# Local attention: a pair of units becomes two head slots of all four row groups

### What does this kernel compute?

```python
def local_attention(q, k, v, window):          # window = 64; q, k, v: (B, 16 heads, N, 8)
    scale = 1.0 / np.sqrt(D)
    scores = jnp.einsum('bhqd,bhkd->bhqk', q, k) * scale
    rows = jnp.arange(N)[:, None]
    cols = jnp.arange(N)[None, :]
    mask = (cols <= rows) & (cols > rows - window)
    scores = jnp.where(mask[None, None], scores, -1e+30)
    probs = jax.nn.softmax(scores, axis=-1)
    return jnp.einsum('bhqk,bhkd->bhqd', probs, v)
# x: 2 sequences of 1024 tokens, model width 128, all float32
```

### Which lines change?

The scores of a pair are two head slots for all four row groups, where they were four head slots for two row groups. Row group g writes bank g, columns 0 to 255, so each pair uses all four banks. The values of a pair write four column groups of 32 partitions in turn. A unit is now two row groups by two head slots, and VectorE does both units' masks and then both maxima.

```diff
             def scores(v):
-                j, g = divmod(2 * v, 4)
+                j, half = divmod(v, 2)
-                if v >= 2:
-                    e.wait_ge(c_add, 2 * v - 2)
+                if v >= 1:
+                    e.wait_ge(c_add, 2 * v)
...
-                for hh in range(4):
-                    for i in range(2):
-                        r = slice(32 * (g + i), 32 * (g + i) + 32)
+                for x in range(2):
+                    for g in range(4):
+                        r = slice(32 * g, 32 * g + 32)
                         for c in range(2):
                             t0 = (j % 4) * P + CH * c
-                            m = e.matmul(PS[CH * c:CH * c + CH, (2 * v + i) % 4, hh * P:(hh + 1) * P],
-                                         qbd[(j // 4) % 2][r, hh, t0:t0 + CH],
+                            m = e.matmul(PS[CH * c:CH * c + CH, g, x * P:(x + 1) * P],
+                                         qbd[(j // 4) % 2][r, 2 * half + x, t0:t0 + CH],
...
-                        if hh == 3:
-                            m.then_inc(c_S, 1)
+                m.then_inc(c_S, 2)

             def values(u):
-                j, g = divmod(u, 4)
+                j, first = divmod(u, 4)
...
-                for hh in range(4):
+                for x in range(2):
                     for c in range(SC):
-                        for i in range(2):
-                            o = (4 * c + hh) * DE
-                            m = e.matmul(PS[32 * (g + i):32 * (g + i) + 32, 6 + j % 2, o:o + DE],
-                                         probT[(u + i) % 4][:, hh * P + CQ * c:hh * P + CQ * c + CQ],
-                                         v9l[:, 2 * j + c // 2, 4 * (g + i) + hh, :], ...)
+                        for g in range(4):
+                            h = first + x
+                            o, k = (4 * c + h) * DE, 2 * (g % 2) + x
+                            m = e.matmul(PS[32 * g:32 * g + 32, 6 + j % 2, o:o + DE],
+                                         probT[(u + g // 2) % 4][:, k * P + CQ * c:k * P + CQ * c + CQ],
+                                         v9l[:, 2 * j + c // 2, 4 * g + h, :], ...)

             def masked(u):
-                e.wait_ge(c_S, u + 1)
+                i = u % 2
+                e.wait_ge(c_S, u - i + 2)
...
-                                PS[:, u % 4, :].rearrange("p (h k) -> p h k", h=4),
+                                PS[:, 2 * i:2 * i + 2, 0:2 * P].rearrange("p g (h k) -> p g h k", h=2),
...
-            masked(0)
-            for u in range(NU):
-                if u + 1 < NU:
-                    masked(u + 1)
+            for u in range(0, NU, 2):
+                masked(u)
+                masked(u + 1)
                 maxima(u)
+                maxima(u + 1)
...
                 if j == 0:
-                    e.wait_ge(c_add, NU - 2)
+                    e.wait_ge(c_add, NU)
```

More of the change, by code:

```diff
@@ L373, in values @@
             def values(u):
-                j, g = divmod(u, 4)
+                j, first = divmod(u, 4)
                 e.wait_ge(c_PT, u + 2)
-                if g == 0 and j >= 2:
+                if first == 0 and j >= 2:
                     e.wait_ge(c_loc, j - 1)
@@ L380, in values @@
                     e.wait_ge(b_w5, 2)
-                for hh in range(4):
+                for x in range(2):
                     for c in range(SC):
-                        for i in range(2):
-                            o = (4 * c + hh) * DE
-                            m = e.matmul(PS[32 * (g + i):32 * (g + i) + 32, 6 + j % 2, o:o + DE],
-                                         probT[(u + i) % 4][:, hh * P + CQ * c:hh * P + CQ * c + CQ],
-                                         v9l[:, 2 * j + c // 2, 4 * (g + i) + hh, :], start=True, stop=True, skip_group_check=True)
+                        for g in range(4):
[3 more added lines that the diff above has]
+                                         probT[(u + g // 2) % 4][:, k * P + CQ * c:k * P + CQ * c + CQ],
+                                         v9l[:, 2 * j + c // 2, 4 * g + h, :], start=True, stop=True, skip_group_check=True)
                 m.then_inc(c_O, 2)
@@ L425, in masked @@
                 c0 = 2 * (u // 4) % NC1
-                e.wait_ge(c_S, u + 1)
+                i = u % 2
+                e.wait_ge(c_S, u - i + 2)
                 if u >= NPB:
                     e.wait_ge(c_T, u - NPB + 1)
-                e.tensor_tensor(prob[u % NPB].rearrange("p (h k) -> p h k", h=4),
-                                PS[:, u % 4, :].rearrange("p (h k) -> p h k", h=4),
-                                cst("nmask0" if c0 == 0 else "nmask").rearrange("p (o k) -> p o k", o=1).to_broadcast([P, 4, P]),
-                                ALU.add).then_inc(c_add, 1)
+                e.tensor_tensor(prob[u % NPB].rearrange("p (g h k) -> p g h k", g=2, h=2),
+                                PS[:, 2 * i:2 * i + 2, 0:2 * P].rearrange("p g (h k) -> p g h k", h=2),
+                                cst("nmask0" if c0 == 0 else "nmask").rearrange("p (g h k) -> p g h k", g=1, h=1)
+                                .to_broadcast([P, 2, 2, P]), ALU.add).then_inc(c_add, 1)
             def maxima(u):
```

### What did one profiled run look like?

One profiled execution on the slowest core, in us unless ns is written; L12 is line 12 of the kernel. 1 busy time (PEld: TensorE's weight loads), 2 busy tenths in 40 slices (PEclk: granted clock), 3 DMA queues, 4 the chain that ended last, 5 costly groups with the idle time before them and its releaser, 6 DMA issues.

```text
span 814.3 us, 29042 instructions
## 1 busy us (share of the span) xinstructions
PE 513.2 (63%) x12692; PEld 380.7 (47%) x12692; DVE 605.3 (74%) x1198; ACT 334.9 (41%) x851; POOL 404.0 (50%) x431
## 2 busy tenths in 40 slices
PE   4899999888797788888888998551000000001867
PEld 3688888666565565655554655540000000001755
DVE  5478888378788677775765325899999999998686
ACT  3656667432333222231321113656554545442234
POOL 4469976545647434351100121047887787787100
PEclk9989999899999989998978999865555555555588
DMA  6100000000000000000000300000000000000001
GB/s 199 21 10 17 18 12 12 14 5 4 18 5 5 16 4 5 5 4 4 1 0 25 81 0 1 3 1 0 0 0 0 0 1 0 0 0 1 2 0 52
DMA packets 11967, 11.19 MB, mean 14 GB/s; under 512 B 5424, under 2 KB 9520, under 8 KB 11712
## 3 DMA queue, kind: packets, MB, share of 16 engines
q1 hardware_dynamic: 11840, 9.33, 4.6%
HBM read 6.15 MB, written 1.08 MB: 9 GB/s over the span
## 4 chain that ended last, share of the span: by engine, by line
PE 49%; DVE 22%; issue 18%; POOL 6%; ACT 4%; DMA 1%; SPq 0%; DVEq 0%; POOLq 0%
PE PS L634 5%; PE PS L541 4%; PE PS L356 4%; PE PS L385 4%; PE PS L370 3%; PE PS L664 3%; PE PS L855 3%; PE PS L617 3%; PE PS L650 2%; PE PS L868 2%; DVE arena L597 2%; PE PS L545 2%; DVE arena L1405 2%; DVE arena L1413 2%; PE PS L314 2%
## 5 line engine op out<-in xcount | busy, mean ns | idle before, releaser
L1072 PE MATMUL PS<-arena 64*64 64x8 f32 x112 | 8.4, 256 | 196.3 <-DVE arena L1457 192.3
L1189 ACT ACTIVATE arena<-arena 128x128 f32<-128x128 f32 x256 | 81.8, 390 | 94.3 <-DVE arena L1413 94.3
L1072 PEld LDWEIGHTS PS<-arena 64*64 64x64 f32 x112 | 7.1, 213 | 199.0 <-DVE arena L1425 193.9
L1275 POOL TENSOR_TENSOR arena<-arena 128x1024 f32<-128x1024 f32 x32 | 75.1, 2348 | 41.8 <-DVE arena L1413 41.8
L744 DVE TENSOR_TENSOR arena<-PS,tri 128x512 f32<-128x512 f32 x80 | 54.8, 686 | 49.7 <-PE PS L634 49.3
L455 POOL TENSOR_TENSOR arena<-arena 128x512 f32<-128x512 f32 x64 | 66.2, 1040 | 32.1 <-DVE arena L438 31.9
L590 POOL TENSOR_TENSOR arena<-arena,quart 128x1024 f32<-128x1024 f32 x32 | 64.2, 2016 | 9.7 <-ACT arena L569 9.7
L814 POOL TENSOR_TENSOR arena<-arena 128x256 f32<-128x256 f32 x16 | 11.7, 731 | 113.4 <-DVE arena L768 113.4
L564 ACT ACTIVATE arena<-PS 128x256 f32<-128x256 f32 (+1 forms) x48 | 16.7, 349 | 107.1 <-PE PS L541 107.1
L429 DVE TENSOR_TENSOR arena<-PS,C 128x512 f32<-128x512 f32 x64 | 43.8, 686 | 19.3 <-PE PS L356 19.3
L634 PE MATMUL PS<-arena 32*32 32x128 f32 x2560 | 50.0, 287 | 11.4 <-DVE arena L744 7.9
(11 more groups left out here) (253 smaller groups left out, 1458.7 us busy)
## 6 DMA issues: line engine op xcount, KB each, us to landing
W<-wpack SPq DMA_DIRECT2D x1, 2532.5 KB, 11.1
arena<-arena SPq DMA_DIRECT2D x128, 16.0 KB
arena<-carry_in SPq DMA_DIRECT2D x4, 512.0 KB, 7.7
X<-x SPq DMA_DIRECT2D x4, 256.0 KB, 3.4
out<-X SPq DMA_DIRECT2D x4, 256.0 KB, 2.3
C<-cpack SPq DMA_DIRECT2D x1, 273.0 KB, 5.5
wkv<-wkT SPq DMA_DIRECT2D x2, 32.0 KB, 10.5
wkv<-wvT SPq DMA_DIRECT2D x2, 32.0 KB, 6.6
```

The costliest lines, as they stand in the source:

```text
L1189: e.activation(Ra[:, cols], Rs[(t - 1) % 4][:, cols], ACT.Copy, scale=alp[:, t, h:h + 1]).then_inc(l_Ra, 1)
L1275: e.tensor_tensor(rq.rearrange("p (n c d) -> p n c d", c=2 * DH, d=DH), ring_[:, r0 * RC:(r0 + 2) * RC].rearrange("p (n c d) -> p n c d", ...
```

### What were the times without the change?

| what | value |
|---|---|
| time, median of 3 | 811.49 us |
| the profiled execution: its own time, its span | 816.1 us, 814.3 us |
| busy share of the span: PE, DVE, POOL, ACT | 63%, 74%, 50%, 41% |
| 56 to 112 us, busy: PE, DVE, POOL, ACT | 56.0, 46.6, 50.1, 38.2 us; 1798 matmuls, 1794 weight loads |
| granted TensorE clock, 42 to 56 and 56 to 112 us | 0.82 and 1.00 of full speed |
| VectorE, mean of one: L438 maxima; L417 and L419 normalising | 676 ns; 250 and 292 ns |
| GpSimd, mean of one: L500, L506 (block means, in turn) | 1277 and 671 ns |
| ScalarE, mean of one: L473 Exp, L469 copy back | 627 and 594 ns |
| TensorE idle before L650 (linear attention), ended by "issue" | 10.1 us in all |

### What was expected?

TensorE was taken to bound the local stage at 3.23 us per pair; periods of about 3.0 in 18 pairs and 2.8 in ten save 4.1 plus 4.3, about 8.5 us: 803 us, between 799 and 809.5.

### What happened to the run time?

About level: a run takes 0.48% less time than it did.

The changed kernel takes 808.79 us (median of 20 runs, 799.86 to 815.27), the kernel before 811.59 us (20 runs, 807.18 to 817.25): ratio 0.9952, 95% interval 0.9929 to 0.9975. It is faster by 2.8 us in the medians; forecast were 8.5. The ratio, which says 3.9 us, leaves out four slow runs of the changed kernel, each more than 1.5% above its fastest, and the medians do not. The profiled execution has a span of 808.1 us, where the one of before has 814.3; single executions scatter by more than the gain, so a stage is better measured inside its own trace. From the first score matmul of local attention to the first score matmul of linear attention the kernel before takes 117.8 us (37.6 to 155.4), the changed one 114.9 us (37.7 to 152.6). That is 2.9 us, the size of the gain.

What follows compares the result with a forecast made beforehand.

Steps and rivals of the forecast that it cites:

- The direction, and the bursts: Local attention's TensorE bursts: scores on eight tiles save 0.4 us per pair, values on four column groups 0.45 us.
- TensorE then needs about 2.4 us, and others bind: Local stage: TensorE's need falls from 3.23 to about 2.4 us per pair, so other engines set the period.
- VectorE (2.7 us): Local stage: VectorE needs four operations at a pitch of 0.6 us and half a normalising per pair, 2.7 us.
- GpSimd (3.0): Local stage: two subtractions of 1.0 us and a block-mean step, 1.28 and 0.67 in turn: 3.0 us in 18 pairs.
- The named brake: TensorE's feed: the local stage would ask for instructions faster than before; that leaves 808 to 811 us.
- The handoff with one set of banks: Local scores: TensorE writes only after both masks; the gap, about 0.9 us, hides under VectorE's two maxima, 1.2 us.
- The slower ending: TensorE waits in a turn for an Exp behind a block mean, reaches scores late, VectorE idles: 3.5 us per pair, 820 us.
- The first pairs, counted as nothing: Start of local stage, lower clock, empty pipeline: matmul gains equal losses from scores waiting for both masks; nothing counted.

### Why the prediction had the direction right and the gain three times too large

**The direction, and the bursts: right.** The forecast was that scores on eight tiles go from 27 to 13 ns per pass and values on four column groups from 16 to 9. Measured were 13.5 ns, and (0.72 - 0.18) / 63 = 8.6 ns. (A pass is one record of a matmul; a float32 matmul has two.) TensorE's own work per pair fell from 3.23 us to 0.63 + 0.12 + 0.96 + 0.65 = 2.36 us (pitches of scores, keep-warm, turns and an unbroken values burst); forecast was 2.4. The Trainium skill, "TensorEngine Tiling (Array Packing)", Key Properties, says that different tiles can run weight loads and matmuls in parallel; by that rule the trace agrees.

**"TensorE then needs about 2.4 us, and others bind": this step failed.** The forecast put VectorE (2.7 us) and GpSimd (3.0) next in line and a period of 2.8 to 3.0. In fact the main cause of the small gain is TensorE's instruction stream. It comes in blocks of about 127 passes (254 instructions, 16.4 KB), and in this stage a block came every 3.88 us on average; 105 passes, one pair, then take 3.21 us. The stage had stood at 3.24 us, so it had nearly no room. TensorE was idle for 14.8 of the 80 us from 56 to 136 us, nearly all of it in stalls that stand 125 to 127 passes apart (once four times that), most of them in mid-burst. While they last, 22 pairs took 3.27 us each, where the kernel before took 3.24; forecast were 2.8 to 3.0. With 76 passes per pair for the same work in time the stalls all but vanished, the stage became 10.3 us shorter and the changed kernel took 796.8 us instead of 808.8; with 12 tiny passes more per pair it took 819.4, the stage 11.6 us longer. The first of these and the count of passes between the stalls show the cause; the second agrees with it, but its passes also brought up to 10 us of work.

**The named brake.** The forecast named TensorE's feed as "a milder brake" that leaves 808 to 811 us, because 10 us of idle time in linear attention ended by "issue", and gave it little weight. It was the case that came true. The evidence to weigh it was in the trace of before. Linear attention has breaks inside one burst of equal matmuls, before whose first matmul all its semaphores are waited for:

```profile
200.97 0.42 PE L650 MATMUL PS<-arena 128*32 128x36 f32 x25
202.33 0.24 PE L650 MATMUL PS<-arena 128*32 128x36 f32 x4 [0.94 <-issue]
```

Its instruction blocks start 3.8 us apart on average (200 to 370 us), so 127 / 3.8 = 33 passes per us; and 1798 matmul passes in 56 us of the local stage are already 32 per us. The Trainium skill, "Runtime: NRT & Kernel Launch", Instruction fetch mechanics, states blocks of 16 KiB, or 256 instructions, fetched ahead, and calls the cost of crossing a boundary "mostly hidden". The block size agrees with 16.4 KB per packet here; hidden the fetch is here only as long as passes are used more slowly than about 33 per us (127 / 3.88), and by that rule alone the forecast of 803 us would have stood.

**The handoff with one set of banks: right.** The forecast was that the gap in which TensorE may write scores hides under VectorE's two maxima. With 76 passes per pair, and so without the stalls, the loop ran at 2.38 and 2.88 us in turn behind the block means, VectorE without a gap.

**The slower ending, a turn held up by an Exp at 3.5 us per pair (820 us): did not come.** The mean pace from 56 to 136 us was 3.2 us per pair, 80 us for 2627 passes of 105 a pair.

**The first pairs, counted as nothing: nearly right.** The first turn starts 8.4 us after the first score (37.7 to 46.1 us) where it was 7.2 (37.6 to 44.8), as the scores of the second and third pair wait for both masks. By the first values burst 0.4 us of loss is left. What the forecast did not have is where the gain came instead: the next five pairs ran at 2.74 us each before the first stall and won 2.5 us, the 22 stalled pairs lost 0.8, and the stretch from 136.84 us to linear attention won 1.6. Together that is the 2.9 us.

**The size without the feed.** With both kernels thinned alike (values matmuls of 18 columns in half the number, and more keep-warm matmuls to fill the time), the old layout has a stage of 118.4 us and the new one of 104.6: 13.8 us, more than the 8.5 forecast. In the new one the pairs with block means ran at 2.93 us (forecast 3.0), those behind them at 2.63 (forecast 2.8, where its own sum for VectorE gave 2.7). Thinning the old layout alone gained nothing (814.0 us, ratio 1.0033), so those 13.8 us belong to the change and not to the thinning, but for 1 us or so: the thinned old layout's period was 3.28 us and not 3.24.

### What carries over to other kernels?

Count TensorE's passes per microsecond before shortening its bursts: a matmul pass and its weight load are two instructions, a float32 matmul is four, and a stage of many small tile matmuls can stand near the rate at which blocks of instructions arrive. Breaks inside a burst that end by "issue", a constant number of passes apart, were its sign here. There the lever is fewer instructions (wider matmuls), not faster ones: 29 passes fewer per pair made the stage 10 us shorter here, and 0.4 us less work per pair in the values gained nothing that the runs resolve.

### What did the runs show of the hardware?

- TensorE's instruction blocks followed each other at 3.72 to 3.88 us on average (66 to 148 us) in the four kernels that stalled in this stage, and at 3.9, 4.6 and 5.3 us in the three that did not (one of them had a single stall of 0.24 us). Single blocks started 3.3 to 4.8 us apart in the changed kernel. Why a block takes that long to come is not settled; its packet alone is on the queue for about 1.1 us. That the spread between runs of one kernel (799.86 to 815.27 us) comes from there too was not tested.
- The order of tiles within a burst matters little over some sixteen passes: eight tiles in two halves, one after the other, took 0.72 us for 32 passes, all eight in turn 0.69, four tiles alone 1.10.
- Passes of 18 columns cost about what passes of 9 do on four column groups: 32 in 0.45 us against 64 in 0.72, (0.45 - 0.18) / 31 = 8.7 ns and 8.6 ns apart.
